# Four-layer graph network: the second pair of heads keeps its exponentials in PSUM until VectorE weighs them

## The diff under test

For the second pair of heads (t = 1) ScalarE writes exp back to the PSUM tile that it read. VectorE reads that tile whole, multiplies it by the edge factor and writes `probs` in SBUF. GpSimd no longer touches the second pair. So the second `big` tile comes free when VectorE has multiplied it (`probs_ready[1]`), not when ScalarE is done. VectorE multiplies step s within step s, where it was step s-1. TensorE makes both score tiles first, then two tiles of maxima, then `attend` and `sum_probs` together, then the rest.

```diff
@@ tensor: score, and the order of a step
-                tile = big_slot(exp_done, step_no(b, g, s) * 2 + t + 1)
+                n = step_no(b, g, s)
+                tile = big_slot(exp_done, n * 2 + 1) if t == 0 else big_slot(probs_ready[1], n + 1)
...
                     score(b, g, s, 0)
-                    for j in maxima[0:1]:
+                    score(b, g, s, 1)
+                    for j in maxima[0:2]:
                         do_job(b, j)
-                    score(b, g, s, 1)
-                    for j in maxima[1:2]:
-                        do_job(b, j)
+                    if s >= LAG:
+                        attend(b, g, s - LAG)
+                        sum_probs(b, g, s - LAG)
...
-                    if s >= LAG:
-                        attend(b, g, s - LAG)
-                    for j in maxima[2:4]:
-                        do_job(b, j)
-                    if s >= LAG:
-                        sum_probs(b, g, s - LAG)
-                    for j in maxima[4:] + others:
+                    for j in maxima[2:] + others:
                         do_job(b, j)
@@ scalar: exps
-                    act.activation(probs[:, slot, t, :, :].rearrange("p h n -> p (h n)"), big_slot()[:, :], ACT.Exp
-                                   ).then_inc(exp_done, 1)
+                    tile = big_slot()
+                    out = probs[:, slot, 0, :, :].rearrange("p h n -> p (h n)") if t == 0 else tile[:, :]
+                    act.activation(out, tile[:, :], ACT.Exp).then_inc(exp_done, 1)
@@ vector: weigh, and the order of a step
-                pr = probs[:, p_slot(s), 1, :, POOL_COLS:]
-                dve.tensor_tensor(pr, pr, et[:, mc, None, nh * HALF + POOL_COLS:(nh + 1) * HALF].to_broadcast(
-                    [P, 2, HALF - POOL_COLS]), ALU.mult).then_inc(probs_ready[1], 1)
+                dve.tensor_tensor(probs[:, p_slot(s), 1, :, :], big_slot()[:, :].rearrange("p (h n) -> p h n", n=HALF),
+                                  et[:, mc, None, nh * HALF:(nh + 1) * HALF].to_broadcast([P, 2, HALF]), ALU.mult
+                                  ).then_inc(probs_ready[1], 1)
...
                     for j in maxima[:2]:
                         do_job(b, j)
-                    if s > 0:
-                        weigh(b, g, s - 1)
+                    skip_big(1)
+                    weigh(b, g, s)
...
-                weigh(b, g, STEPS - 1)
@@ gpsimd: weigh
-                pool.wait_ge(exp_done, n * 2 + 2)
-                pr = probs[:, p_slot(s), 1, :, 0:POOL_COLS]
-                pool.tensor_tensor(pr, pr, et[:, mc, None, nh * HALF:nh * HALF + POOL_COLS].to_broadcast([P, 2, POOL_COLS]),
-                                   ALU.mult).then_inc(probs_ready[2], 1)
```

More of the change, by code:

```diff
@@ L30 @@
 MAX_UNITS = GH * NC * 2
-POOL_COLS = 128
 LAG = 2
@@ L178, in attention_layer @@
         scored, exp_done, pv_done, pv_copied = sem("scored"), sem("exp_done"), sem("pv_done"), sem("pv_copied")
-        probs_ready = [sem(f"probs_ready{t}") for t in range(3)]
+        probs_ready = [sem(f"probs_ready{t}") for t in range(2)]
         sums_out, sums_in, recip_ready, recip_out, recip_in = (
@@ L236, in jobs_at @@
             if s == STEPS - 1 and here:
-                others.append(("max_rows", nb, ng))
+                maxima.append(("max_rows", nb, ng))
             return maxima, others
@@ L944, in _ @@
         def _(dve):
-            n_small = 0
+            n_small = n_big = 0
             def small_slot():
@@ L954, in skip_small, with big_slot, skip_big @@
                 n_small += count
+            def big_slot():
+                nonlocal n_big
+                n_big += 1
+                return big[(n_big - 1) % 2]
+            def skip_big(count):
+                nonlocal n_big
+                n_big += count
             def layernorm_stats(src, mv_sem):
@@ L1072, in phase @@
                     maxima, others = jobs_at(g, s, first, last)
-                    if any(j[0] == "max_rows" for j in others):
+                    if any(j[0] == "max_rows" for j in maxima):
                         negate_max(b + g, 1 - g)
@@ L1076, in phase @@
                         do_job(b, j)
-                    if s > 0:
-                        weigh(b, g, s - 1)
+                    skip_big(1)
+                    weigh(b, g, s)
+                    if s == QK_STEP and not last:
+                        skip_big(2)
+                    if g == 0 and not (first or is_l0) and s in CLOSE_STEPS:
+                        skip_big(1)
                     if s == 3 and not (first or is_l0 or g == 1):
@@ L1101, in phase @@
                         recip(b, 2 * g)
-                weigh(b, g, STEPS - 1)
+                if g == 1 and not last:
+                    skip_big(2)
             def y_stats(b, j):
```

## The program it belongs to

```python
logits = jnp.einsum('bhqd,bhkd->bhqk', q, k) / np.sqrt(DK)
logits = logits + jnp.log(jnp.clip(adj, ADJ_MIN, None))[:, None, :, :]
attn = jax.nn.softmax(logits, axis=-1)
out = jnp.einsum('bhqk,bhkd->bhqd', attn, v)
```

## Where the time went without the edit

| | |
|---|---|
| time, median of 3 runs | 6748.92 us (6748.26 to 6751.24) |
| span of the profiled execution | 6736.4 us |
| TensorE (PE) busy | 5477.8 us, 81% |
| VectorE (DVE) busy | 4572.6 us, 68% |
| GpSimd (POOL) busy | 3631.6 us, 54% |
| ScalarE (ACT) busy | 2552.6 us, 38% |
| attention steps in the program | 768 (3 layers x 8 graphs x 2 groups x 16) |

### Profiler output for the unedited kernel

The page is one execution under the profiler, slowest core; times in us unless marked ns, Lnnn a source line. Parts: engine busy times, 40 slices in busy tenths (PEclk is TensorE's granted clock), DMA queues, the critical chain, the costliest instruction groups (busy, mean ns, idle before and its releaser), DMA issues. The chain is left out here.

```text
span 6736.4 us, 82377 instructions
## 1 busy us (share of the span) xinstructions
PE 5477.8 (81%) x26368; PEld 2766.3 (41%) x26368; DVE 4572.6 (68%) x5682; ACT 2552.6 (38%) x3028; POOL 3631.6 (54%) x2045
## 2 busy tenths in 40 slices
PE   6888888888888867888888888577788888888886
PEld 3353443534344443333333333466533333333332
DVE  6756567575756527777777776365477787778784
ACT  2433334242433413434343434354333333443343
POOL 2535446273635624766666667300036766677667
PEclk7989999998989988999999999788889998999998
DMA  3112111121212012221323122232322222222220
GB/s 97 51 39 67 44 49 53 40 57 48 61 31 65 27 43 67 68 73 53 84 61 84 49 77 61 73 107 84 94 62 69 62 63 63 80 56 67 62 77 26
DMA packets 269703, 419.70 MB, mean 62 GB/s; under 512 B 63234, under 2 KB 161922, under 8 KB 269314
## 3 DMA queue, kind: packets, MB, share of 16 engines
q1 hardware_dynamic: 269314, 414.47, 22.1%
HBM read 225.59 MB, written 35.13 MB: 39 GB/s over the span
## 5 line engine op out<-in xcount | busy, mean ns | idle before, releaser
L1247 POOL TENSOR_TENSOR L_probs<-L_probs,L_edge_t 128x1024 f32<-128x1024 f32 x768 | 1952.6, 2542 | 1895.5 <-ACT L_probs L842 1895.5
L1006 DVE TENSOR_REDUCE L_max_part<-L_small 128x1 f32<-128x512 f32 x2880 | 1896.3, 683 | 1055.8 <-PE L_small L565 1049.3
L842 ACT ACTIVATE L_probs<-L_big 128x1024 f32<-128x1024 f32 x1536 | 1505.6, 1024 | 1332.0 <-PE L_big L595 1331.2
L1052 DVE TENSOR_TENSOR L_probs<-L_probs,L_edge_t 128x768 f32<-128x768 f32 x768 | 1558.7, 2031 | 169.6 <-ACT L_probs L842 169.6
L565 PE MATMUL L_small<-L_k_stack,L_q_stack 96*128 96x512 f32 (+1 forms) x2880 | 1282.6, 485 | 391.8 <-DVE L_max_part L1006 362.9
L595 PE MATMUL L_big<-L_q_stack,L_k_stack 98*128 98x512 f32 (+1 forms) x3072 | 1094.6, 451 | 46.2 <-issue 25.9
L565 PEld LDWEIGHTS L_small<-L_k_stack,L_q_stack 96*128 96x128 f32 (+1 forms) x2880 | 546.7, 201 | 1264.9 <-DVE L_max_part L1006 1029.3
L1251 POOL TENSOR_TENSOR L_probs<-L_probs,L_edge_t 128x256 f32<-128x256 f32 x768 | 949.4, 1236 | 5.5 <-ACT L_probs L842 5.0
L609 PE MATMUL L_pv<-L_probs,L_v 128*32 128x512 f32 x6144 | 870.1, 639 | 98.3 <-POOL L_probs L1251 67.6
L615 PE MATMUL L_rowsum<-L_probs,ones 128*32 128x512 f32 x6144 | 851.8, 626 | 0.0
L595 PEld LDWEIGHTS L_big<-L_q_stack,L_k_stack 98*128 98x128 f32 (+1 forms) x3072 | 585.4, 209 | 376.3 <-issue 215.8
(11 more groups left out here) (119 smaller groups left out, 4932.9 us busy)
## 6 DMA issues: line engine op xcount, KB each, us to landing
L_adj<-in_adj SPq DMA_DIRECT2D x384, 256.0 KB, 2.7
L_q_stack<-L_split_hi SPq DMA_DIRECT2D x384, 128.0 KB, 2.4
L_k_stack<-L_split_hi SPq DMA_DIRECT2D x384, 128.0 KB, 2.4
L_adj<-in_adj SPq DMA_DIRECT2D x64, 512.0 KB, 3.6
L_q_stack<-L_split_lo SPq DMA_DIRECT2D x192, 128.0 KB, 2.4
L_k_stack<-L_split_lo SPq DMA_DIRECT2D x192, 128.0 KB, 2.4
L_recip_bc<-recips_by_row SPq DMA_DIRECT2D x96, 256.0 KB
x_after_L<-L_y SPq DMA_DIRECT2D x40, 512.0 KB, 3.0
```

The lines of the kernel that those rows point to most:

```text
L842: act.activation(probs[:, slot, t, :, :].rearrange("p h n -> p (h n)"), big_slot()[:, :], ACT.Exp).then_inc(exp_done, 1)
L1006: dve.tensor_reduce(max_part[:, h * NC + c, mh:mh + 1], tile[:, :], AX.X, ALU.max).then_inc(max_taken, 1)
L1052: dve.tensor_tensor(pr, pr, et[:, mc, None, nh * HALF + POOL_COLS:(nh + 1) * HALF].to_broadcast([P, 2, HALF - POOL_COLS]), ALU.mult).then_ ...
L1247: pool.tensor_tensor(pr, pr, et[:, mc, None, nh * HALF:(nh + 1) * HALF].to_broadcast([P, 2, HALF]), ALU.mult).then_inc(probs_ready[0], 1)
```

## On the chip

The kernel now needs 5.0% less time.

The kernel after took 6404.95 us (median of 4 runs, 6401.0 to 6409.07) against 6748.59 us before: a ratio of 0.9496, 95% interval 0.9482 to 0.9509, or 344 us less. The profiled execution's span fell from 6736.4 to 6404.8 us.

The account below looks back on a forecast made before the run. TensorE was taken as nearest its limit, held up by VectorE: its waits of 565 + 68 = 633 us could come off. Two thirds, 420 us, from 6749 gave about 6330 us, range 6160 to 6580 us.

Parts of the forecast that it names:

- The multiply from PSUM takes about 1.22 us, and VectorE saves 620 us on it: VectorE's multiply of the whole second pair: about 1.22 us from PSUM, saving some 0.8 us in each of 768 steps, 620 us.
- ScalarE's exp stays as it is: ScalarE's exp, now written back to PSUM for the second pair: expected to stay as it is.
- GpSimd loses 1.24 us a step, which frees TensorE: GpSimd's part of the second pair: 1.24 us a step goes, freeing L0's steps without maxima; TensorE had waited 67.6 us.
- Two thirds of 633 us come off, 420 us: TensorE's waits, 565 us for VectorE plus 68 for GpSimd: 420 us come off, as some turn into other waits.
- the multiply before a score tile: TensorE's second score tile now waits for VectorE's multiply of the step before; named as a new wait, no size given.
- The new order of TensorE's work has no price in the sum: TensorE's changed order of score tiles, maxima and attend: the forecast's sum had no term for its cost.
- The multiply goes on contending, and the time rises to about 7000 us: VectorE's multiply, edge factor still in SBUF: 2.7 us, 0.67 more a step, half on the path; chance of slower 0.07.
- One step of the forecast: VectorE instructions reading PSUM show no spread (1024 elements 1.210 to 1.223 us, 512 elements 0.802 to 0.814), unlike the multiply.

## Review

### Why the prediction was right, and where its sum was off

The forecast was 6330 us, with a range of 6160 to 6580 us; 6404.95 us was measured, 344 us less than before where 420 us were forecast.

The main cause of the measured outcome: VectorE's multiply of the second pair no longer waits for GpSimd's multiply, because one of its two operands now comes from PSUM. Its mean went from 2.031 us for 768 columns to 1.221 us for 1024. Putting that operand back in SBUF, with all else as in the new kernel (the PSUM tile then comes free with exp), brought the median to 2.571 us and the time to 7003 us, 598 us more; with GpSimd's multiply left out as well, the operand in SBUF cost 11 us (6347 against 6337 us).

The Trainium skill says the same in SBUF — State Buffer, section "Who interferes with whom": a VectorE instruction with two SBUF inputs contends with a GpSimd instruction that reads SBUF, and one with at most one SBUF input, outside its two-port modes, does not. The traces agree: 1191 to 1227 ns in all 768 instructions with one operand in PSUM, 1190 to 3471 ns with both in SBUF.

Point by point:

- *The multiply from PSUM takes about 1.22 us, and VectorE saves 620 us on it.* Right: 1.221 us, and 1558.7 - 937.5 = 621 us. The row that gave the figure, an addition of 1024 elements with one operand in PSUM at 1.210 to 1.223 us, is an instruction of the same kind and shape. What else the forecast took from that row is judged below the points.
- *ScalarE's exp stays as it is.* Right: 1.023 us into SBUF and 1.023 us back into PSUM.
- *GpSimd loses 1.24 us a step, which frees TensorE.* The waits for GpSimd before `attend` went, 68 us of them behind its second multiply. But the relief was small: with 768 multiplies of 0.77 us put back on GpSimd the kernel took 6453 us, 48 us more. The 1.24 us were also not all work. The instruction's least was 0.716 us and its median 1.438 us, and it was slow where VectorE's multiply was under way: a median of 1.442 us for the 503 that started then, 0.737 us for the other 265. So GpSimd was held up by VectorE as well.
- *Two thirds of 633 us come off, 420 us.* This is the term that was mis-sized: 344 us came off. No row gave the two thirds; they were a judgement. Of the 633 us, TensorE's waits for the maxima fell from 565 to 354 us and the 68 us for GpSimd went: 278 us, or 44%. Some waits that the forecast did not list shrank as well, and others came in: 48.5 us for the multiply before a score tile, which it had named, and 29 us more before the transpose of the maxima. In the profiled executions TensorE's idle time fell by 258 us in all (1258.6 to 1001.0), and its busy time by 74 us.
- *The new order of TensorE's work has no price in the sum.* This is the step that was missing. It costs time. With the new data path and the old order on TensorE (and the job that turns the maxima into rows back in its old place) the kernel took 6359 us, 45 us less than the new kernel, and the waits for the maxima were 257 us. With the old data path, the new order and the multiply in its own step the kernel took 6909 us, 166 us more than the kernel before, though the multiply took no more time in all (1540.9 against 1558.7 us). Together:

| | old order | new order |
|---|---|---|
| second pair multiplied in SBUF, GpSimd's share kept | 6743 us | 6909 us |
| second pair multiplied whole from PSUM | 6359 us | 6405 us |

  The two lines do not differ by quite the same step: in the first, the old order also has VectorE's multiply one step late, in the second it does not. The old order with the new data path comes to 383 us less than the kernel before beside it, close to the 420 us of the forecast. In the order of the new kernel the third and fourth tile of maxima, and where there is one the transpose of the adjacency, follow each other at the end of the step with no other work of TensorE between, and each needs a buffer that comes free only with one of VectorE's reductions, 0.684 us each. That this is what the waits of 97 us more come from is read from the order and the waits; no run changed the placing of those tiles alone.
- *The multiply goes on contending, and the time rises to about 7000 us.* This was the way in which the forecast could have failed: the edge factor, still read from SBUF, would be enough to hold the multiply up. It was not. The kernel with both operands in SBUF comes nearest to that case and took 7003 us, but that this is the forecast's figure is luck. The forecast reckoned with 0.67 us more a step, half of it on the path. The mean rose by 0.27 us only (2.031 to 2.297 us), and the new order by itself, with 768 columns, already cost 166 of the 260 us above the kernel before.

One step of the forecast was right by luck. It took from the row of additions, and from a row of 512 elements read from PSUM, that an instruction that reads PSUM is not held up by GpSimd, because these rows show no spread. But in the trace GpSimd was at rest beside all 32 additions of that line and all 32 instructions of the other row (but for under 0.03 us), so they could not have shown a wait. One of the additions, between GpSimd's instructions:

```profile
342.04 2.34 POOL L1239 TENSOR_TENSOR L_v<-L_v,L_bv_bc 128x1024 f32<-128x1024 f32 x1 [1.20 <-ACT L_v L832]
...
344.46 1.22 DVE L1115 TENSOR_TENSOR L_x_rows<-L_x_rows,L_big 128x1024 f32<-128x1024 f32 x1 [13.07 <-PE L_big L683]
...
347.65 0.20 POOL L1223 TENSOR_TENSOR L_ln_var<-L_ln_mv,L_ln_eps 128x4 f32<-128x4 f32 x1 [3.27 <-DVE L_ln_mv L961]
```

A row that bore on it was there, though for an instruction with one input: of the 2880 reductions of maxima out of PSUM 1993 ran beside GpSimd, and all 2880 took 0.620 to 0.694 us. That a second operand, in SBUF, does no harm was seen only in the new kernel, where 734 of 768 multiplies overlap GpSimd's work and none took over 1.227 us.

In the kernel with both operands in SBUF not all of the loss is idle time: of 594 us more span than the new kernel, 414 us are TensorE's idle time and 180 us its busy time, at a mean granted clock of 0.878 against 0.902 (a mean over stretches at its two levels, 2.4 and 1.2 GHz).

### What to carry to other kernels

Where VectorE and GpSimd multiply side by side, look at the spread of a VectorE instruction, not at its mean: here a least value of 0.925 us and a median of 2.028 us meant that it waits for something inside the instruction, where no wait for a semaphore shows it. Before a row is taken as proof that another form does not wait, look whether GpSimd was at work beside it. If one of the operands has just been in PSUM, try leaving it there: that took the wait out here, even with a third more columns, at the price of 48.5 us in which TensorE waited for the PSUM tile. And time a new order of instructions apart from the new data path: here the one hid a loss of 45 us behind a gain of 383.

### What the hardware showed that was not expected

VectorE's multiply can be passed over several times. In the kernel before, one took 5.98 us, where 0.925 us was the least. The timeline there:

```profile
3014.87 0.74 POOL L1251 TENSOR_TENSOR L_probs<-L_probs,L_edge_t 128x256 f32<-128x256 f32 x1
3015.41 5.98 DVE L1052 TENSOR_TENSOR L_probs<-L_probs,L_edge_t 128x768 f32<-128x768 f32 x1
...
3015.56 1.04 POOL L1233 TENSOR_TENSOR L_adj<-L_adj,L_adj_floor 128x512 f32<-128x512 f32 x1
3016.56 2.34 POOL L1247 TENSOR_TENSOR L_probs<-L_probs,L_edge_t 128x1024 f32<-128x1024 f32 x1
3018.86 0.73 POOL L1251 TENSOR_TENSOR L_probs<-L_probs,L_edge_t 128x256 f32<-128x256 f32 x1
3019.54 1.04 POOL L1233 TENSOR_TENSOR L_adj<-L_adj,L_adj_floor 128x512 f32<-128x512 f32 x1
```

Five instructions of GpSimd ran back to back, and VectorE ended at 3021.39 us, 0.81 us after the last of them (3020.58 us). Elsewhere in the same kernel VectorE got in between two:

```profile
5758.02 2.38 POOL L1247 TENSOR_TENSOR L_probs<-L_probs,L_edge_t 128x1024 f32<-128x1024 f32 x1 [0.20 <-ACT L_probs L842]
5758.47 2.75 DVE L1052 TENSOR_TENSOR L_probs<-L_probs,L_edge_t 128x768 f32<-128x768 f32 x1
...
5760.35 1.44 POOL L1251 TENSOR_TENSOR L_probs<-L_probs,L_edge_t 128x256 f32<-128x256 f32 x1
```

GpSimd's large multiply was done at 5760.40 us, VectorE ended at 5761.22 us, and GpSimd's small multiply, 0.716 us at the least, took 1.44 us: this time GpSimd waited. Over the whole kernel that is the common case, as 1.438 us is the small multiply's median:

```profile
L1251 POOL TENSOR_TENSOR L_probs<-L_probs,L_edge_t x768: 716/1438/1730, 120.9 to 6682.2; 128x256 f32<-128x256 f32 x192
```

The Trainium skill (SBUF — State Buffer, section "SBUF: two separate sides") has whichever of the two starts first hold the shared ports for its whole instruction. Each single wait here agrees with that, but not that VectorE, waiting since 3015.41 us, came behind four instructions that GpSimd started later. What decides who is next was not tested.

ScalarE's exp was hardly faster into PSUM: the medians of 768 each, in the kernel after, are 1023 ns into SBUF and 1019 ns into PSUM:

```profile
L839 ACT ACTIVATE L_probs<-L_big x768: 1012/1023/1046, 117.4 to 6348.7; 128x1024 f32<-128x1024 f32 x192
L839 ACT ACTIVATE L_big<-L_big x768: 1008/1019/1060, 118.3 to 6349.6; 128x1024 f32<-128x1024 f32 x192
```

The Trainium skill (ScalarE: Activation LUTs, section "Step-by-step: what each stage is for") calls ScalarE to PSUM faster than to SBUF; for 1024 columns of float32 read from PSUM the difference here is 4 ns.
